# Row products three key tiles behind, four key products first, and a new order of the first splits

### What does this kernel compute?

```python
x = x + _L0_attn_ref(_layernorm(x, axis=-1), Wq, Wk, Wv, Wo)
x = x + _L0_xattn_ref(ctx_1024, _layernorm(x, axis=-1), W_a, W_p, V_p)
x = x + _L0_ffn_ref(_layernorm(x, axis=-1), rhs)

def _L0_attn_ref(x, Wq, Wk, Wv, Wo):
    q = relu(rope(split_heads(x @ Wq)))
    k = relu(rope(split_heads(x @ Wk)))
    v = split_heads(x @ Wv)
    v_pad = pad(v, one more column of 1.0)
    vk = einsum('bhke,bhkd->bhed', v_pad, k)
    num = einsum('bhed,bhld->bhle', vk, q)
    attn = num[..., :-1] / (num[..., -1:] + 1e-6)
    return merge_heads(attn) @ Wo
```

### Which lines change?

The constant `LAG = 3` replaces the 2 in TensorE's loop: `y_sum(i - 3)` follows `k_product(i)`, and the loop runs two steps further. The low half of `x_T` tile 1 moves from GpSimd to VectorE. ScalarE and GpSimd split tile 3 of `x_T` ahead of the first norm; the splits `x_hi` and `x_lo` of a tile come one step later. VectorE's third `x_statistics` follows `k_mul(0)`. ScalarE's `column_sum("wq", 1)` and `context_keys_out()` follow `k_hi(i - 1)`.

```diff
--- before.py
+++ after.py
@@ -28,6 +28,7 @@
 RHS_STEP = 10
 
 RING = 3
+LAG = 3
 
 THREE_BANKS = 8
 
@@ -471,19 +472,18 @@
                 pool.wait_ge(s["x2_set"], t + 1)
                 pool.tensor_tensor(q_x[:, t, :], q_x[:, t, :], late[t % 2], ALU.add).then_inc(s["outd_set"], 1)
 
-            xT_lo(1)
             first_scale(0)
+            pool.wait_ge(s["xTl_set"], 1)
             xT_lo(2)
             first_scale(1)
-            x_lo(0)
+            xT_lo(3)
             for i in range(1, T + 1):
                 k_rope(i - 1)
                 if i == 1:
                     first_scale(2)
-                if tile(i + 2):
+                if i > 1 and tile(i + 2):
                     xT_lo(i + 2)
-                if tile(i):
-                    x_lo(i)
+                x_lo(i - 1)
                 if tile(i + 2):
                     first_scale(i + 2)
                 if own(i - 1):
@@ -610,19 +610,19 @@
             xT_hi(1)
             xT_hi(2)
             column_sum("wk", 0)
+            xT_hi(3)
             first_norm(0)
-            x_hi(0)
             for i in range(1, T + 1):
-                if tile(i + 2):
+                if i > 1 and tile(i + 2):
                     xT_hi(i + 2)
+                if tile(i):
+                    first_norm(i)
+                x_hi(i - 1)
+                k_hi(i - 1)
                 if i == WQ_STEP + DC + 3:
                     column_sum("wq", 1)
                 if i == KEY_STEP + 1:
                     context_keys_out()
-                if tile(i):
-                    first_norm(i)
-                    x_hi(i)
-                k_hi(i - 1)
                 if own(i - 1):
                     q_out(i - 1 - OWN)
                 if WQ_STEP <= i < WQ_STEP + DC:
@@ -915,12 +915,14 @@
             split_lo(xTl[:, 0, :], xt[:, 0, :], xTh[:, 0, :], "xTl_first")
             for c in range(DC):
                 weight_lo("wk", wkh, wkl, wk_s, c)
+            dve.wait_ge(s["xTh_set"], 2)
+            split_lo(xTl[:, 1, :], xt[:, 1, :], xTh[:, 1, :], "xTl_set")
             x_statistics(0)
             x_statistics(1)
             first_bias(0)
-            x_statistics(2)
             k_centre(0)
             k_mul(0)
+            x_statistics(2)
             first_bias(1)
             k_centre(1)
             k_mul(1)
@@ -1326,13 +1328,13 @@
 
             warm_up()
             first_keys()
-            for i in range(1, T + 1):
+            for i in range(1, T - 1 + LAG):
                 if tile(i):
                     k_product(i)
                 if own(i):
                     q_product(i - OWN)
-                if tile(i - 2):
-                    y_sum(i - 2)
+                if tile(i - LAG):
+                    y_sum(i - LAG)
                 if i == WQ_STEP + DC + 2:
                     wq_sums()
                 if i == KEY_STEP:
```

### What does the profiler show before the change?

One profiled execution on the slowest core, in us unless ns is written; L12 is line 12 of the kernel. 1 busy time (PEld: TensorE's weight loads), 2 busy tenths in 40 slices (PEclk: granted clock), 3 DMA queues, 4 the chain that ended last, 5 costly groups with the idle time before them and its releaser, 6 DMA issues.

```text
span 169.5 us, 2489 instructions; the slowest of 8 cores (167.8 to 169.5 us)
## 1 busy us (share of the span) xinstructions
PE 157.6 (93%) x736; PEld 121.7 (72%) x736; DVE 128.6 (76%) x260; ACT 80.3 (47%) x159; POOL 115.9 (68%) x155
## 2 busy tenths in 40 slices
PE   7899499999999999999999999996989999999890
PEld 7576378888888789888888888883785889674240
DVE  0458979999999989095989994594558634899964
ACT  5346725753554253532424253902807346677440
POOL 1038999999999999877988486531782444176750
PEclk9999969999999999999999999999999999999999
DMA  6893696599685579690000001006000000000303
GB/s 137 227 303 113 197 225 226 192 221 226 210 189 137 174 138 358 197 271 4 0 2 0 0 0 4 0 0 62 0 0 0 2 4 0 2 2 0 128 0 124
DMA packets 11335, 17.26 MB, mean 102 GB/s; under 512 B 2793, under 2 KB 3433, under 8 KB 11322
## 3 DMA queue, kind: packets, MB, share of 16 engines
q1 hardware_dynamic: 11322, 17.10, 37.0%
HBM read 16.05 MB, written 1.05 MB: 101 GB/s over the span
## 4 chain that ended last, share of the span: by engine, by line
PE 65%; DVE 12%; issue 6%; DMA 5%; ACT 5%; POOL 3%; SPq 2%; DVEq 0%; POOLq 0%
PE bank L1215 52%; DMA xin<-in_x 5%; PE bank L1361 2%; PE bank L1300 2%; PE bank L1370 2%; DVE bank L816 1%; DVE kT L824 1%; PE bank L1458 1%; PE bank L1381 1%; SPq L260 1%; DVE bn L884 1%; DVE sm_ L1080 1%; DVE xc L1067 1%; POOL R L396 1%; PE bank L1479 1%
## 5 line engine op out<-in xcount | busy, mean ns | idle before, releaser
L1215 PE MATMUL bank<-wkh,R 128*128 128x512 f32 x152 | 51.7, 401 | 0.3 <-POOL R L388 0.3
L1215 PE MATMUL bank<-R 128*128 128x512 f32 x192 | 48.7, 404 | 2.2 <-DVE R L893 2.2
L1215 PEld LDWEIGHTS bank<-R 128*128 128x128 f32 x192 | 37.0, 194 | 11.0 <-DVE R L893 2.6
L1215 PEld LDWEIGHTS bank<-wkh,R 128*128 128x128 f32 x152 | 28.6, 188 | 7.5 <-POOL R L388 1.2
L1215 PE MATMUL bank<-wkl,R 128*128 128x512 f32 x76 | 29.7, 390 | 0.0
L396 POOL TENSOR_TENSOR R<-xn,R 128x512 fp32r<-128x512 f32 x16 | 24.3, 1522 | 5.3 <-ACT R L531 5.2
L388 POOL TENSOR_TENSOR R<-xt,R 128x512 fp32r<-128x512 f32 x15 | 19.9, 1330 | 9.3 <-ACT R L531 9.3
L816 DVE SCALAR_TENSOR_TENSOR bank<-wsum,st,bank 128x512 f32<-128x512 f32 x20 | 15.0, 748 | 8.6 <-PE bank L1215 8.6
L559 ACT ACTIVATE R<-kr 128x512 fp32r<-128x512 f32 x16 | 10.0, 625 | 21.8 <-POOL kr L381 21.8
L379 POOL TENSOR_TENSOR kr<-kT 128x256 f32<-128x256 f32 x16 | 13.0, 815 | 6.6 <-DVE kT L824 6.6
L1215 PEld LDWEIGHTS bank<-wkl,R 128*128 128x128 f32 x76 | 14.3, 188 | 3.1 <-issue 0.2
(11 more groups left out here) (147 smaller groups left out, 262.0 us busy)
## 6 DMA issues: line engine op xcount, KB each, us to landing
xt<-in_x_T SPq DMA_DIRECT2D x16, 256.0 KB, 5.5
xin<-in_x SPq DMA_DIRECT2D x12, 256.0 KB, 3.4
stage_k<-in_wk SPq DMA_DIRECT2D x4, 256.0 KB, 5.8
stage_q<-in_wq SPq DMA_DIRECT2D x4, 256.0 KB, 4.6
stage_k<-in_wa_T SPq DMA_DIRECT2D x4, 256.0 KB, 4.4
x_own<-in_x SPq DMA_DIRECT2D x4, 256.0 KB, 5.1
wv_s<-in_wv SPq DMA_DIRECT2D x4, 256.0 KB, 5.0
stage_q<-in_rhs_T SPq DMA_DIRECT2D x4, 256.0 KB, 4.6
```

The lines of the kernel that those rows point to most:

```text
L1215: last = pe.matmul(ps, a(c), m(c), start=opens and c == 0 and k == 0, stop=closes and c == n - 1 and k == 2)
```

### How fast was the old version?

| what | value |
|---|---|
| time, median of 3 runs | 170.95 us (170.62 to 173.24) |
| profiled execution: its time, the span of its slowest core | 171.35 us, 169.5 us (core 2) |
| spans of the 8 cores | 167.8 to 169.5 us |
| granted TensorE clock, mean of the span | 0.990 (core 2), 0.994 to 1.000 (others) |
| busy: PE, PEld, DVE, ACT, POOL | 157.6, 121.7, 128.6, 80.3, 115.9 us |

### Faster or slower?

Slower: a run takes 4.0% more time than it did.

| what | before | after |
|---|---|---|
| time, median | 170.78 us (170.46 to 173.24, 4 runs) | 177.43 us (177.22 to 178.09, 4 runs) |
| ratio, 95% interval | | 1.040 (1.037 to 1.043) |
| profiled execution: time, slowest span | 171.35, 169.5 us | 177.22, 175.4 us |

A forecast was written before the change was run, and what follows sets the result against it. TensorE bounds the middle; 3 to 4 us won at the start is mostly given back to VectorE and GpSimd. Plus 1, minus 1.5, a little from the clock: about zero, so 170.8 us, range 168.4 to 173.4.

The forecast's parts named there:

- The gap ahead of the first row product: TensorE's 2.2 us wait for the first keys' low half, with slow clock behind; filled by a fourth key product, 3 to 4 us.
- VectorE and GpSimd, as full as TensorE: From 30 to 57 us both are as busy as TensorE (5.43, 5.42 of 5.50 us), so most of the gain is given back.
- The ninth key product would wait: Its bank's last reader ends at 48.7 us, TensorE is there at 46; one of two new waits of about 2.5 us.
- the `wq` sum as long again: The column sum of wq needs an addition that ends at 56.6 us; the other new wait of about 2.5 us.
- The core would come out about 1 us behind: TensorE leaves the VectorE stage about 1 us behind the old schedule, with one row product of 2.8 us less done.
- the key sum's 1.5 us would absorb it: The key sum's later 1.5 us wait for VectorE takes up the lag: plus 1, minus 1.5, sum about zero.
- The way to the other side: The two new waits lower the clock, 1.5 us each, plus a lost row product: 174.5 us; slower by over 2% 0.13.
- the lost row product: With the longer lag TensorE has one row product of 2.8 us less behind it at the column sum of wq.

### Why was the prediction wrong?

The main cause: the change moves ScalarE's copy of the `wq` column sum behind the split of the keys, and with the longer lag TensorE arrives at the context keys early enough to wait for it, 1.0 us on six cores and 1.8 us on two. Those two went on at half the clock for some ten microseconds, which cost about 5 us (5.1 us of clock missing on the slowest core), and the slowest core is the time. With that copy (and the output of the context keys) put back in its old place, and all else of the change kept, the kernel took 171.33 us against 171.1 before, ratio 1.001; with one matmul of zeros filling that wait it took 172.90 us, and with zeros ahead of the `wq` sum's wait instead four of five runs stayed at 176.3 us or more.

Point by point:

- The gap ahead of the first row product, 2.2 us and a lower clock behind it on the slowest core, would be filled, worth 3 to 4 us at the start. It was filled: on that core TensorE is busy in all of 14 to 22 us, and the clock there stays at 1.00. But right behind that row product the next key product now waits 1.3 us for GpSimd's low half of `x_T`, which the prediction did not have (on core 1 there are two new waits, 0.3 and 0.8 us, for 2.1 us before). By the time at which TensorE arrives at the `wq` sum, with the row product of 2.8 us that it has not done charged to it and the wait at the ninth key product taken out, the start won about 1.7 us on core 2 and 1.4 us on core 1. This term was put at twice its size.
- VectorE and GpSimd, as full as TensorE from 30 to 57 us, would take the gain back. They did. TensorE reached the `wq` sum's wait and was let go at 55.7 us on core 2, where I had 56.6. From 22 to 62 us the chain that ended last runs mostly on GpSimd: its share of the span rose from 3% to 23%.
- The ninth key product would wait about 2.5 us for its bank, the `wq` sum as long again. Measured: 1.3 to 1.5 us and 1.5 us on six cores, 0.2 and 2.0 us on two. The mechanism holds on six cores, and the waits are smaller, as the start won less.
- The core would come out about 1 us behind, and the key sum's 1.5 us would absorb it, sum zero. The prediction's own figures give 1.5 us here (a row product of 2.8 us less, let go 1.3 us earlier); core 1 came out about 1.6 us behind, core 2 only about 0.5. What failed in this step is a wait left out, and the main loss hangs on it. The prediction counted two new waits and not the third: the diff shows the column sum moved behind the key split, and nothing was computed for it. It costs 1.0 us even where the clock holds, so such a core ended 1.4 us late (169.6 against 168.2 us). Without that third wait the time is as forecast: spans 167.6 to 168.6 us, and 171.33 us. That the start won only half of the forecast hardly mattered there, since the wait for the `wq` sum still took what was won.
- The way to the other side was a lower clock, 1.5 us for each of the two waits with the lost row product on top, 174.5 us. The kind of loss was right, the trigger and size were not: the wait for the `wq` sum does not lower the clock (2.0 us long on a core that ended at 167.6 us), the wait ahead of the context keys does, and it costs 5.1 us and not 1.5. Before the change the two slow windows had 1.7 us of clock missing; here the half clock lasts about three times as long. What follows the wait is different too, forty small matmuls: the first 32 take 6.1 us on the slow core and 3.8 on the others, and the clock is still at 0.50 behind them. These small matmuls may be why it lasts so long, but no run changed them, so that is not shown. The prediction gave 0.13 to a slowdown of over 2%; in the maximum over eight cores the loss was there in all four executions.

So the step that failed is the wait put at nothing, 1.0 us on six cores and 1.8 us on two, and with it the price of a lower clock, 5.1 us instead of 1.5.

The granted clock on the two slow cores was 0.50 of full over whole windows. The Trainium skill, "TensorE: Matmul & The Clock Gate", section "What's actually happening", gives the gated clock as 1.2 GHz and the full one as 2.4, with nothing between. The windows at 0.50 agree; a window at 0.90 or 0.82 is then a mean over both.

The lag itself gained nothing even without the late copy. Of the 2.2 us gap on the slowest core of before (2.1 us on core 1), 1.3 us (1.1 us) comes back at once as waits for GpSimd's low halves. The rest goes into the waits for the key bank and the `wq` sum, 1.5 us each on core 1. With the lag taken away from the change it took 173.5 us: the new order of the splits opens a gap of 3.0 us ahead of the first row product. Going back to two tiles right behind the ninth key product, ahead of the `wq` sum, gave 173.2 us: the late splits make the key sum at the end wait 2.1 us, with a lower clock behind it on two cores.

Open: what tells a wait of 1.8 us that drops the clock from one that does not. One core with the same 1.8 us ahead of the same matmuls stayed at 1.00. That core had its wait for the `wq` sum filled with zeros; four other runs of its kernel had fallen cores all the same. It is also open why cores 2 and 5 waited 0.2 us at the ninth key product where the others waited 1.3 to 1.5, which is what brings them early to the copy. Nor was the copy of the column sum put back without the output of the context keys; the trace names only the copy as what TensorE waited for.

### What carries over to other kernels?

When one engine is let run ahead, list every semaphore that it waits on and recompute when each is set, those of other engines' reordered small steps too: here a 0.6 us copy, moved by some places (with the output of the context keys), was worth 6 us. Recompute too what the engine meets right behind a gap that you fill. A wait of one to two microseconds can cost several times its length by the clock; here that happened ahead of a run of small matmuls and not in a 2.0 us wait with large ones behind it. On eight cores the unluckiest one sets the time, so look at the span and clock of every core and not at the mean. Matmuls on zeros in such a wait are a cheap way to tell the wait from the clock.

### What did the runs show of the hardware?

- A wait of 1.8 us ahead of 40 matmuls of 82 columns was followed by a granted clock of 0.50 (1.2 of 2.4 GHz) on two of eight cores; a wait of 2.0 us with matmuls of 512 columns behind it was not, on the cores looked at here. Before the change, a wait of 2.2 us ahead of large matmuls was followed by 0.82 and 0.76 over eight microseconds on one core, and without the lag a wait of 3.0 us by 0.59 over four.
- The clock missing behind a wait was 1.7 us on core 2 before the change and 5.1 us on core 2 after it.
- The drop differs from run to run and from core to core: with zeros ahead of the `wq` sum only, the same kernel gave 172.3 us in one run and 176.3 to 177.4 in four, with one to three late cores.
- VectorE's low half of the keys took 0.69 us with GpSimd idle and 1.34 us beside GpSimd's subtraction.
